# Macaron layer on eight cores: shared products over 47 slots, skipped gather rows, and a bf16 gate table in DRAM

**Profile.** One profiled execution on the slowest core, in us unless ns is written; L12 is line 12 of the kernel. 1 busy time (PEld: TensorE's weight loads), 2 busy tenths in 40 slices (PEclk: granted clock), 3 DMA queues, 4 the chain that ended last, 5 costly groups with the idle time before them and its releaser, 6 DMA issues.

```text
span 1952.8 us, 26110 instructions; the slowest of 8 cores (1924.1 to 1952.8 us)
## 1 busy us (share of the span) xinstructions
PE 1652.8 (85%) x8642; PEld 769.9 (39%) x8642; DVE 694.2 (36%) x1049; ACT 459.3 (24%) x672; POOL 611.3 (31%) x651
## 2 busy tenths in 40 slices
PE   5879999999996484999987778799998899665996
PEld 2434444444442132444433334344444444222442
DVE  4361222222221015776646665422222222111345
ACT  1212222222221011322363322122222232111000
POOL 3213233443443112343342212333343344231122
PEclk9778888999997596999988988899999999887998
DMA  9817686899799987444162336448569978997688
GB/s 234 181 48 138 133 160 129 171 200 217 177 191 189 174 201 212 151 134 149 65 151 92 108 92 194 97 97 185 118 143 172 197 156 173 199 197 146 194 255 273
DMA packets 100975, 316.94 MB, mean 162 GB/s; under 512 B 37104, under 2 KB 37104, under 8 KB 86640
## 3 DMA queue, kind: packets, MB, share of 16 engines
q0 software_dynamic: 65712, 196.25, 54.1%
q1 hardware_dynamic: 35136, 119.03, 17.2%
HBM read 777.59 MB, written 83.89 MB: 441 GB/s over the span
## 4 chain that ended last, share of the span: by engine, by line
PE 62%; DMA 25%; DVE 5%; issue 4%; another core or an unknown queue 2%; ACT 2%; POOL 1%; SPq 0%; DVEq 0%; ACTq 0%; POOLq 0%
PE pb L322 10%; PE pb L327 10%; DMA xg<-xn_d,tok 8%; PE pb L372 7%; PE pb L356 7%; PE pb L350 7%; DMA wup<-WuA,idx 6%; PE pb L422 5%; DMA out<-xin 4%; PE pb L435 3%; PE pb L446 3%; DMA yg<-y_d,posi 3%; PE pb L485 2%; PE pb L338 2%
## 5 line engine op out<-in xcount | busy, mean ns | idle before, releaser
L322 PE MATMUL pb<-xnT,ss 128*128 128x512 bf16 x1024 | 265.0, 406 | 4.6 <-DMA ss<-Ss_d 4.6
L327 PE MATMUL pb<-xnT,ss 128*128 128x512 bf16 x1024 | 258.3, 398 | 1.2 <-DVE hsh L787 1.1
L422 PE MATMUL pb<-wsd,hsh 128*128 128x512 bf16 x1024 | 227.9, 383 | 8.6 <-DVE xin L979 8.2
L356 PE MATMUL pb<-wup,xgT 128*128 128x512 bf16 x768 | 197.9, 404 | 27.0 <-DMA wup<-WuA,idx 27.0
L350 PE MATMUL pb<-wgt,xgT 128*128 128x512 bf16 x768 | 197.7, 404 | 26.4 <-DMA wgt<-WgA,idx 23.2
L787 DVE TENSOR_TENSOR hsh<-ssg,pb 128x512 bf16<-128x512 bf16 x128 | 88.0, 688 | 360.1 <-PE pb L327 355.1
L1181 POOL DMA_INDIRECT wgt<-WgA,idx x94 | 93.2, 991 | 353.8 <-PE pb L350 343.6
L372 PE MATMUL pb<-wdn,hT 128*128 128x512 bf16 x768 | 202.3, 411 | 0.0
L937 DVE TENSOR_TENSOR ht<-sg,pb 128x512 bf16<-128x512 bf16 x96 | 66.1, 688 | 351.4 <-PE pb L356 343.7
L650 ACT ACTIVATE ssg<-pb 128x512 bf16<-128x512 f32 x128 | 76.4, 597 | 373.0 <-PE pb L322 364.9
L665 ACT ACTIVATE xgT<-pb 128x1024 bf16<-128x1024 bf16 x96 | 98.2, 1023 | 276.2 <-PE pb L338 276.2
(11 more groups left out here) (166 smaller groups left out, 1755.9 us busy)
## 6 DMA issues: line engine op xcount, KB each, us to landing
y_d<-ysb SPq DMA_DIRECT2D x96, 512.0 KB
xin<-x_in SPq DMA_DIRECT2D x32, 512.0 KB, 7.3
ss<-Ss_d POOLq DMA_DIRECT2D x32, 512.0 KB, 10.8
xn_d<-xn_tok SPq DMA_DIRECT2D x32, 256.0 KB, 4.8
wsd<-Wsd_d POOLq DMA_DIRECT2D x8, 1024.0 KB, 37.1
x_d<-xin SPq DMA_DIRECT2D x16, 512.0 KB, 5.1
x1r<-x_d SPq DMA_DIRECT2D x16, 512.0 KB, 5.5
x_d<-x1r SPq DMA_DIRECT2D x16, 512.0 KB, 2.8
```

Source lines behind the costliest of these rows:

```text
L322: m = e.matmul(pb[6][:, :], ss[j % 4][:, ch(kc)], xnT[:, kc, t * 512:(t + 1) * 512], start=(kc == 0), stop=(kc == KC - 1))
L327: m = e.matmul(pb[7][:, :], ss[j % 4][:, ch(8 + kc)], xnT[:, kc, t * 512:(t + 1) * 512], start=(kc == 0), stop=(kc == KC - 1))
L356: m = e.matmul(pb[1][:, :], xgT[:, kc, :], half(wup[l], kc), start=(kc == 0), stop=(kc == KC - 1))
L422: m = e.matmul(pb[b + n][:, :], hsh[:, hc, ch(c)], wsd[:, hc * 1024 + n * 512:hc * 1024 + n * 512 + 512], start=(hc == 0), stop=(hc == 15))
```

**Old kernel.**

- median of 3 runs: 1953.24 us (1944.41 to 1954.26)
- profiled execution: 1954.43 us; span of the slowest core 1952.8 us
- spans of the eight cores: 1924.1 to 1952.8 us
- TensorE matmul busy: 1652.8 us (85%)
- VectorE, ScalarE, GpSimd busy: 36%, 24%, 31%
- chain that ended last: PE 62%, DMA 25%, DVE 5%, issue 4%
- DMA queue q0 (GpSimd): 196.25 MB, 54.1% of 16 engines' span
- DMA queue q1 (SyncE): 119.03 MB, 17.2%

**Task.**

```python
def ffn(x, Wg, We_gate, We_up, We_down, Ws_gate, Ws_up, Ws_down, Wsg):
    gates = softmax(xt @ Wg.T)                      # 16 experts
    scores, inds = top_k(gates, 2)                  # each token goes to 2 experts
    g = einsum('td,ehd->teh', xt, We_gate)          # 1024 -> 512
    u = einsum('td,ehd->teh', xt, We_up)
    y_all = einsum('teh,edh->ted', silu(g) * u, We_down)
    y = sum(y_all[chosen] * scores)
    shared = silu(xt @ Ws_gate.T) * (xt @ Ws_up.T) @ Ws_down.T     # hidden 2048
    return y + sigmoid(xt @ Wsg.T) * shared

x = x + 0.5 * ffn(layernorm(x), ...)
x = x + linear_attention(layernorm(x), Wq, Wk, Wv, Wo, ...)        # elu + 1 feature map, 16 heads
x = x + 0.5 * ffn(layernorm(x), ...)
```

**Patch.** Blocks and slots go from 48 to 47 (the lanes get 16, 16 and 15). `S_SLOT` gives the same 44 and 51 shared units to the slots, but over 41 and 43 slots instead of 38. Rows of a block without a token get an index beyond the table, so that the gather leaves them out. In the first FFN's keys and values stage, GpSimd copies the gate table to bf16 in DRAM, one expert with each chunk, and the second FFN fetches its gate weights from the copy. The loads of `wv` and `wq` move behind the first gathers and to chunk 4. The down table of the shared expert (`wsd`) is still sent one quarter a slot, from the first slot at which all units are out.

```diff
-NSLOT = LANES * STEPS
+LSTEPS = (16, 16, 15)
+NSLOT = 47
+NYS = (24, 23)
-S_SLOT = ([2] * 6 + [1] * 32 + [0] * 10, [2] * 13 + [1] * 25 + [0] * 10)
+S_SLOT = ([2] * 3 + [1] * 38 + [0] * 6, [2] * 8 + [1] * 35 + [0] * 4)
...
+    Wg16 = nc.dram_tensor("Wg16", [NEXP * 128, 4096], BF16)
...
-                e.tensor_scalar(same[:, :], pb[5][:, 48:96], 128.0, None, op0=ALU.mult).then_inc(s_rt, 1)
+                e.tensor_scalar(same[:, :], pb[5][:, 48:96], 128.0, float(T), op0=ALU.mult,
+                                op1=ALU.add).then_inc(s_rt, 1)
...
-                fetch(wgt[l], WgA, blk(p), d_gt[l])
+                fetch(wgt[l], Wg16 if f else WgA, blk(p), d_gt[l])
...
+            def convert(i):
+                r = slice(i * 128, i * 128 + 128)
+                e.dma_start(Wg16[r, :], WgA[r, :]).then_inc(d_cv, 16)
...
             def rows_in(f, p):
+                if p == 0:
+                    e.wait_ge(s_xz, f + 1)
...
-                                     in_offset=bass.IndirectOffsetOnAxis(ap=tok[:, b:b + 1], axis=0)
-                                     ).then_inc(d_xg[p % 3], 16)
+                                     in_offset=bass.IndirectOffsetOnAxis(ap=tok[:, b:b + 1], axis=0),
+                                     bounds_check=last_tok, oob_is_err=False).then_inc(d_xg[p % 3], 16)
...
+                e.memset(xg3[:, :], 0.0).then_inc(s_xz, 1)          # in dispatch(f)
...
+                if f == 1:
+                    e.wait_ge(d_cv, 16 * NEXP)
                 load_gate(f, 0)
...
-            e.iota(iotaC[:, :], pattern=[[0, 2], [1, 16]], base=0, channel_multiplier=0,
+            e.iota(iotaC[:, :], pattern=[[0, 2], [1, 16]], base=-NCH, channel_multiplier=0,
...
-            e.wait_ge(s_u, NSLOT)
-            e.dma_start(wv.rearrange("p k o -> p (k o)"), Wv_d[:, :]).then_inc(d_wv, 16)
             for q in range(3):
                 gather(0, q)
-            e.dma_start(wq.rearrange("p k o -> p (k o)"), Wq_d[:, :]).then_inc(d_wq, 16)
+            e.dma_start(wv.rearrange("p k o -> p (k o)"), Wv_d[:, :]).then_inc(d_wv, 16)
...
+                if c == 4:
+                    e.dma_start(wq.rearrange("p k o -> p (k o)"), Wq_d[:, :]).then_inc(d_wq, 16)
+                if c >= 1:
+                    convert(c)                                      # convert(0) follows the last chunk
```

More of the change, by code:

```diff
@@ L29 @@
 STEPS = 16
-NSLOT = LANES * STEPS
+LSTEPS = (16, 16, 15)
+NSLOT = 47
+NBLK = 48
+NYS = (24, 23)
 NROW = NSLOT * 128
@@ L48, in blk @@
     step = p // LANES
-    return (step, NSLOT - 1 - step, STEPS + step)[p % LANES]
+    return (step, NSLOT - 1 - step, 16 + step)[p % LANES]
 def build():
@@ L147, in build @@
     iotaR = at("iotaR", W3 + 66560, [128, 128])
+    xg3 = at("xg3", WK + 13312, [128, 3 * D], BF16)
     xn1 = [at(f"xn1_{i}", WK + 2048 * i, [128, D], BF16) for i in range(2)]
@@ L201, in build @@
         d_ss, d_gt, d_up, d_dn = sems("d_ss", 4), sems("d_gt", 3), sems("d_up", 3), sems("d_dn", 3)
+        d_cv = sem("d_cv")
         d_wsd, d_wk, d_wv, d_wq, d_wo = sem("d_wsd"), sem("d_wk"), sem("d_wv"), sem("d_wq"), sem("d_wo")
@@ L213, in build @@
         s_lg, s_rt, s_rk = sem("s_lg"), sem("s_rt"), sem("s_rk")
+        s_xz = sem("s_xz")
         s_ir, s_bh, s_tk = sem("s_ir"), sem("s_bh"), sem("s_tk")
@@ L263, in landed @@
             if l == 0:
-                return 16 * (f * (STEPS + 1) + step + 2)
-            return 16 * (f * STEPS + step + 1)
+                return 16 * (f * 17 + step + 2)
+            return 16 * (f * LSTEPS[l] + step + 1)
         @block.tensor
@@ L332, in bxt @@
                 g = f * NSLOT + p
-                e.wait_ge(d_xg[p % 3], 16 * (f * 16 + p // 3 + 1))
+                e.wait_ge(d_xg[p % 3], 16 * (f * LSTEPS[p % 3] + p // 3 + 1))
                 wait(e, s_bxe, g)
@@ L668, in blocks @@
                         e.wait_ge(s_d, 2 * (g - 1) + 1)
-                        wait(e, d_ys[(p - 1) % 2], 16 * (f * 24 + (p - 1) // 2))
+                        wait(e, d_ys[(p - 1) % 2], 16 * (f * NYS[(p - 1) % 2] + (p - 1) // 2))
                         e.activation(half(ysb[(p - 1) % 2], 0), pb[4][:, :], AF.Copy).then_inc(s_y0, 1)
@@ L765, in norm @@
                     if c == 0:
-                        e.wait_ge(d_ys[0], 16 * 24)
-                        e.wait_ge(d_ys[1], 16 * 24)
+                        e.wait_ge(d_ys[0], 16 * NYS[0])
+                        e.wait_ge(d_ys[1], 16 * NYS[1])
                     if c >= 2:
@@ L806, in route @@
                     for l in range(LANES):
[L807 to L810, removed]
+                        e.wait_ge(d_gt[l], landed(0, l, LSTEPS[l] - 1))
+                        e.wait_ge(d_up[l], landed(0, l, LSTEPS[l] - 1))
+                        e.wait_ge(d_dn[l], landed(0, l, LSTEPS[l] - 1))
+                        e.wait_ge(d_xg[l], 16 * LSTEPS[l])
                 else:
@@ L908, in route @@
                 e.wait_ge(s_rt, b + 37)
-                e.tensor_tensor(same[:, 1:32], eb[:, 1:32], eb[:, 0:31], op=ALU.is_equal).then_inc(s_rt, 1)
+                e.tensor_tensor(same[:, 1:31], eb[:, 1:31], eb[:, 0:30], op=ALU.is_equal).then_inc(s_rt, 1)
                 e.tensor_scalar(same[:, 0:1], eb[:, 0:1], 0.0, None, op0=ALU.is_equal).then_inc(s_rt, 1)
-                e.tensor_tensor(same[:, 32:47], eb[:, 32:47], eb[:, 33:48], op=ALU.is_equal).then_inc(s_rt, 1)
+                e.tensor_tensor(same[:, 31:47], eb[:, 31:47], eb[:, 32:48], op=ALU.is_equal).then_inc(s_rt, 1)
                 e.wait_ge(s_rt, b + 38)
@@ L1158, in _ @@
             last_row = e.to_reg(NEXP * 128 - 1)
+            last_tok = e.to_reg(T - 1)
             def rstd(n, c):
@@ L1235, in dispatch @@
                     e.wait_ge(s_o, 32)
+                    e.wait_ge(d_x2s[4], 32)
                 else:
                     e.wait_ge(s_nx, 16)
+                e.memset(xg3[:, :], 0.0).then_inc(s_xz, 1)
                 e.iota(iotaR[:, :], pattern=[[1, 128]], base=0, channel_multiplier=0,
@@ L1248, in dispatch @@
                     rows_in(f, p)
-                e.wait_ge(d_gt[0], 16 * (f * (STEPS + 1) + 1))
+                e.wait_ge(d_gt[0], 16 * (f * 17 + 1))
+                if f == 1:
+                    e.wait_ge(d_cv, 16 * NEXP)
                 load_gate(f, 0)
-                e.wait_ge(d_up[0], 16 * (f * (STEPS + 1) + 1))
+                e.wait_ge(d_up[0], 16 * (f * 17 + 1))
                 load_up(f, 0)
-                e.wait_ge(d_dn[0], 16 * (f * (STEPS + 1) + 1))
+                e.wait_ge(d_dn[0], 16 * (f * 17 + 1))
                 load_down(f, 0)
@@ L1260, in dispatch, with load_wsd @@
                 ss_after(f, 16, S_PRE[f])
+            def load_wsd(i):
+                q = slice(i * 4096, i * 4096 + 4096)
+                e.dma_start(wsd[:, q], Wsd_d[:, q]).then_inc(d_wsd, 16)
             def blocks(f):
@@ L1276, in blocks @@
                             e.wait_ge(s_su, 64 * (f + 1))
-                        q = slice(sent * 4096, sent * 4096 + 4096)
-                        e.dma_start(wsd[:, q], Wsd_d[:, q]).then_inc(d_wsd, 16)
+                        load_wsd(sent)
                         sent += 1
+                for q in range(sent, 4):
+                    load_wsd(q)
                 if f == 0:
@@ L1287, in gather @@
                     e.wait_ge(s_d, 2 * NSLOT * (f + 1))
-                    e.wait_ge(d_ys[0], 16 * 24 * (f + 1))
-                    e.wait_ge(d_ys[1], 16 * 24 * (f + 1))
+                    e.wait_ge(d_ys[0], 16 * NYS[0] * (f + 1))
+                    e.wait_ge(d_ys[1], 16 * NYS[1] * (f + 1))
                 if q >= 3:
@@ L1376, in _ @@
             e.memset(ksmat[:, :, :], 0.0).then_inc(s_z0, 1)
+            convert(0)
             for j in range(4):
@@ L1462, in _ @@
                     for l in range(LANES):
-                        e.wait_ge(d_xg[l], 16 * STEPS)
+                        e.wait_ge(d_xg[l], 16 * LSTEPS[l])
                 if c >= 1:
```

**Estimate beforehand.** Both FFNs were taken as bound by TensorE at first and by DMA later. The terms -30 - 57 + 8 - 12 + 12 gave -79, about 1874 us; the forecast was 1876 us, range 1835 to 1925.

**Outcome.** New time over old: 0.9669, so faster.

The changed kernel takes 1882.51 us (median, 1881.36 to 1886.4) against 1948.83 us for the kernel before in the same comparison: ratio 0.9669, 95% interval 0.9622 to 0.9716, some 65 us less. All eight cores are shorter (1852.6 to 1884.8 us).

The account below looks back on a forecast made before the run.

Parts of the forecast that it names:

- Thinner early slots move loads into idle DMA time.: First FFN's slots: loads move into idle DMA time; with skipped rows and dropped slot, 527 us becomes 497, 30 less.
- A gate load from a bf16 table costs half, 54 us of DMA work less.: Second FFN: about 18 gate loads of 1 MB each save 3 us; TensorE becomes the bound, about 505 us, 57 less.
- Waiting for `wsd` returns 8.: Second FFN: `wsd` is sent only four slots before it is needed, so waiting for it gives back 8 us.
- Keys and values: plus 12.: Keys and values stage: 16 conversions add 93 us of DMA work, DMA reaches 0.92, gathers queue behind them: plus 12 us.
- The skipped rows and the dropped slot, 12 us of DMA work.: Each FFN: skipped rows and the dropped slot take out some 12 us of DMA work.
- Moving two loads saves about 12.: Between FFN and keys TensorE waits 33.6 us once; moving two of `wk`, `wv`, `wq` saves about 12 us.
- The strongest way to end slower: DRAM-to-DRAM conversion costs twice as much, stretching the 200 us stage by 80; bf16 fetches no cheaper: 1985 us.

**Why the prediction was right.**

The forecast was 1876 us with a range of 1835 to 1925; 1882.5 us was measured, some 65 us less than before where 79 were summed. The direction and the mechanism held. The sizes did not, and that the sum still came close is in part luck: the two FFNs' slots gave 127 us where 87 were forecast, and `wsd` and the stage of keys and values took back 65 where 20 were.

**Main cause.** The slots of both FFNs were bound by TensorE at first and by the DMA engines later, and the change does three things about that: it takes work off the DMA queue, it spreads TensorE's spare work (the shared expert's products) over the slots that waited, and it drops a slot. The slots lost 48 us in the first FFN and 79 us in the second (medians of eight cores, 561 to 513 us and 564 to 485 us). About half was kept. No part does it alone. With the dropped slot and the moved loads alone the kernel had a ratio of 0.989 to the kernel before; with the spread added, 0.983; with the lighter DMA queue as well (rows skipped, bf16 gate fetches), 0.967. Undoing one part of the full change cost 1.4% (28 us) for the spread, 1.1% (21 us) for the skipped rows and 0.4% (8 us, within the intervals) for the gate table. In the slots these three parts nearly add up: undone one at a time they cost 37 us in the first FFN and 69 us in the second, undone together 42 and 69.

**"Thinner early slots move loads into idle DMA time."** The first FFN was to gain 30 us. Its slots lost 48 us and gave 12 back, 36 net. With the old shares put back alone, its slots grew by 19 us, and in an early stretch of the second FFN (1240 to 1440 us) the cores moved 144.5 GB/s instead of 157: the loads do move forward. The forecast put the wait for `wsd` in the second FFN only; it came in both.

**"A gate load from a bf16 table costs half, 54 us of DMA work less."** Measured with the copy made and not used, against the changed kernel: 397 and 342 us of the software queue's time for the same MB written, 55 us less (median of the eight cores 49). The second FFN was to gain 57 us with 8 back for `wsd`; it gained 79 with 27 back, 52 net against 49. Both sizes were off, and they cancelled. The forecast let TensorE become the bound with its 491 us of busy time kept. It did become the bound, but its busy time in this FFN's slots fell from 500 to 474 us (medians of eight cores): 6 us of that came with the dropped slot and the moved loads alone, and beyond it the granted clock in the slots rose from 0.935 to 0.97. On the slowest core it was 0.90 in the later part of these slots before, with TensorE idle for 68 us of 360, and 0.99 after, with 13 us idle of 291; that fewer waits brought the clock back is a reading that fits, and no run tries it alone.

**"Waiting for `wsd` returns 8."** This term was mis-sized: it returned 39 us over both FFNs. `wsd`, the shared expert's down table, takes the place of the input of the shared products, so it can't be sent before the last of them. With the old shares (9 last slots without any) the wait was zero; with 6 and 4 such slots it was 12 and 27 us. TensorE waits 28.4 us in one piece, on DMA engines that are 0.95 busy. The spread bought 61 us in the slots (19 + 42) and paid 39 of them for `wsd`.

**"Keys and values: plus 12."** Also mis-sized: 223 us became 249, plus 26, and without the conversions it was 224. The mechanism was the forecast one, gathers behind conversions in one queue (their median time to landing went from 5.4 to 15.5 us, and VectorE stood up to 17.5 us for one of them). The price was taken from SBUF loads, 5.8 us for a written MB; a conversion from DRAM to DRAM took up to 8.9 us, so DMA share reached 0.94 with `wq` in the same stretch. Hence the table is nearly a wash: without it the second FFN's slots take 24 us more and keys and values 25 us less, and the ratio is 0.971 against 0.967, with overlapping intervals.

**"The skipped rows and the dropped slot, 12 us of DMA work."** Too small: gathering the rows again cost 30 us of the software queue's time in the first FFN for 4.0 MB, 7.5 us a written MB, though it reads half as much for it as a float32 weight; in the second FFN it cost 31 us. The traces show what was dropped. The rows of 2 KB travel two to a packet of 4,096 bytes, and gathering all rows puts some 960 such packets in each FFN in place of packets of 8 bytes. For each of them the summed time of the queue's 4,096-byte packets grew by 392 to 603 ns (by core and FFN); a packet of real rows took a mean of 180 to 232 ns (by core) in the last 130 us of the changed kernel's second set of slots. The Trainium skill (DMA: Bandwidth & Descriptors, "Why small descriptors are slow (HBM only)") names a fixed cost per packet, which by its figures would be an estimated 2% on 4,096 bytes (128 beats and 3); the measured price is beyond that. All idle rows read the same row 0, which fits their higher price, but idle rows spread over different addresses were not tried.

**"Moving two loads saves about 12."** The step to the keys (from the first shared down product) went from 62 to 52 us, and to 50 us with nothing but the dropped slot and the moved loads. TensorE's longest wait in it, the 33.6 us that the forecast named on one core, went from 36.5 to 24.2 us (medians of eight cores).

**The strongest way to end slower** was a conversion at twice the price with fetches no cheaper. The conversion cost about 1.5 times the price assumed, and the fetches were cheaper by 55 us of queue time, where 54 were forecast.

Still open: how the 21 us of the rest divide between the dropped slot and the moved loads (the stages say 16 and 12, the whole kernel less), and what an earlier place for `wsd` would give.

**What to carry to other kernels.**

Where a loop of slots is compute-bound first and DMA-bound later, spreading independent matmuls over it brings loads forward, and lightening its queue shortens the later slots; here the two added up. Two ways to lighten the same queue overlap: the skipped rows gave the second FFN's slots 12 us without the bf16 table and 3 us with it. Before thinning the last slots' slack, look for a load that can only start when the spread work is over: here it took back 39 of 61 us. A conversion done "beside" a stage whose gathers share its queue costs the latency of those gathers, so price it from the same kind of transfer and count it as queue time.

**What was not expected of the hardware.**

A gather that leaves out rows by an index beyond the table saves time and bytes but not packets: the software queue's count was 25870 with the rows skipped and 25842 with all of them, in the first FFN's slots. Packets of 4,096 bytes (two rows) became packets of 8 bytes, so that those under 512 bytes rose by 962. All queues in these slots (core 2), with all rows and then with the rows skipped:

```profile
DMA packets 32256, 93.98 MB, mean 176 GB/s; under 512 B 15817, under 2 KB 15817, under 8 KB 25903
```

```profile
DMA packets 32307, 90.04 MB, mean 173 GB/s; under 512 B 16779, under 2 KB 16779, under 8 KB 25970
```

The granted clock of the early slots differed between neighbours in one execution of the kernel before. Cores 4, 5 and 6, all on one die, in the same 200 us (140 to 340 us):

```profile
140.00:340.00 200.00, 198.11 (x885) 88.64 (x884) 40.26 (x69) 45.74 (x66) 68.32 (x72) 0.81 0.71 139
...
140.00:340.00 200.00, 196.17 (x895) 89.14 (x896) 44.09 (x77) 43.78 (x64) 65.53 (x70) 0.80 0.75 148
...
140.00:340.00 200.00, 196.02 (x1057) 95.80 (x1077) 48.47 (x80) 54.63 (x81) 83.07 (x88) 1.00 0.86 173
```

The other six cores had 0.98 to 1.00 there. So the granted clock of 0.81 that the trace of the kernel before has on core 4 from 158 to 345 us belongs to the core that was profiled, not to the stage, and a comparison of that row with the changed kernel's 0.99 would have credited the change with a clock that it did not bring; medians over the cores avoid this. The Trainium skill (TensorE: Matmul & The Clock Gate, "Seeing it yourself") describes a limiter that takes a whole die to 13/16 of the clock, 0.81; here two cores of a die had it and two had not.
